# Mixture-of-experts stage: normalized rows and scaled rows made by ScalarE in place of VectorE

### Which function is being tuned?

```python
x = x + L0_attn(layernorm(x));  x = x + L0_ffn(layernorm(x));  x = x + L1_attn(layernorm(x))
x = x + L1_ffn(layernorm(x))

def L1_ffn(z):                                  # z: 8192 rows of 128
    for _ in range(2):                          # LOOPS
        z_norm = z * rsqrt(mean(z * z) + 1e-6) * norm_w
        scores = softmax(z_norm @ router_w)     # 8 experts
        top-2 of scores, divided by their sum + 1e-9, give cw
        mixed = sum_e cw[:, e] * ((silu(z_norm @ w1[e]) * (z_norm @ w3[e])) @ w2[e])
        z = z + mixed
    return z
```

### What does the change do?

In the first loop, z = (x - mean) * rstd is made by ScalarE as `Identity(x * scale + shift)`, with `scale` a copy of rstd and `shift` = -mean * rstd, both by VectorE. In both loops, the scaled rows xn = z * rstd are made by ScalarE at stages 14 to 17, two tiles in each, where VectorE made them at stages 16 and 17, four in each; `root` is a copy of rstd made by VectorE at stage 9. New semaphores `moments_ready` and `root_ready` hand these over.

```diff
             def side(k, s):          # scalar
+                t0 = tiles_of(k)
+                if s == 4 and k < GROUPS:
+                    act.wait_ge(moments_ready, k + 1)
+                    for t in range(IT):
+                        last = act.activation(z[:, t0 + t, :], x[:, t0 + t, :], ACT.Identity, bias=shift[:, t:t + 1],
+                                              scale=scale[:, t:t + 1])
+                    last.then_inc(z_ready, 1)
+                if s in (14, 15, 16, 17) and routes(k):
+                    if s == 14:
+                        act.wait_ge(root_ready, k + 1)
+                        if k >= 3:
+                            act.wait_ge(scattered[k % 3], 16 * 2 * IT * (k // 3))
+                        if k < GROUPS:
+                            act.wait_ge(z_ready, k + 1)
+                        else:
+                            act.wait_ge(added, k - GROUPS + 1)
+                    for t in range(2 * (s - 14), 2 * (s - 13)):
+                        last = act.activation(xn[:, k % 3, t, :], z[:, t0 + t, :], ACT.Copy, scale=root[:, t:t + 1])
+                    if s == 17:
+                        last.then_inc(xn_ready, 1)
...
                     if s == 4:       # vector
+                        if k >= 1:
+                            dve.wait_ge(z_ready, k)
+                        dve.tensor_copy(scale[:, :], rstd[:, :])
                         c.link(dve.tensor_tensor(var[:, :], var[:, :], rstd[:, :], ALU.mult))
-                        for t in range(IT):
-                            last = dve.tensor_scalar(zs[:, t, :], xs[:, t, :],
-                                                     mean[:, t:t + 1], rstd[:, t:t + 1], ALU.subtract, ALU.mult)
-                        last.then_inc(z_ready, 1)
-                        dve.wait_ge(z_ready, k + 1)
+                        dve.scalar_tensor_tensor(shift[:, :], mean[:, :], -1.0, rstd[:, :], ALU.mult, ALU.mult)\
+                           .then_inc(moments_ready, 1)
...
-                if s in (16, 17):
-                    if s == 16 and k >= 3:
-                        dve.wait_ge(scattered[k % 3], 16 * 2 * IT * (k // 3))
-                    for t in range(IT // 2 * (s - 16), IT // 2 * (s - 15)):
-                        last = dve.tensor_scalar(xn[:, k % 3, t, :], zs[:, t, :], rstd[:, t:t + 1], None, ALU.mult)
-                    if s == 17:
-                        last.then_inc(xn_ready, 1)
-                        dve.wait_ge(xn_ready, k + 1)
+                if s == 9:
+                    if k >= 1:
+                        dve.wait_ge(xn_ready, k)
+                    dve.tensor_copy(root[:, :], rstd[:, :]).then_inc(root_ready, 1)
```

More of the change, by code:

```diff
@@ L1042, in experts @@
         second = sb("second", [P, IT], F32)
+        scale, shift, root = (sb(name, [P, IT], F32) for name in ("scale", "shift", "root"))
         e2 = sb("e2", [P, IT], F32)
@@ L1088, in experts @@
         side_chain = sem("side_chain")
+        moments_ready, root_ready = sem("moments_ready"), sem("root_ready")
         def tiles_of(k):
```

### What does the profiler show before the change?

One profiled execution on the slowest core, in us unless ns is written; L12 is line 12 of the kernel. 1 busy time (PEld: TensorE's weight loads), 2 busy tenths in 40 slices (PEclk: granted clock), 3 DMA queues, 4 the chain that ended last, 5 costly groups with the idle time before them and its releaser, 6 DMA issues. The chain is left out here.

```text
span 2470.4 us, 46993 instructions
## 1 busy us (share of the span) xinstructions
PE 2060.4 (83%) x14679; PEld 1001.2 (41%) x14679; DVE 1905.6 (77%) x5670; ACT 1463.8 (59%) x3341; POOL 1218.2 (49%) x1708
## 2 busy tenths in 40 slices
PE   1799999999988887688988889886588899999992
PEld 0222222222222454344444444442355667666661
DVE  7599999999996776578777787784777777767655
ACT  0288888888888222276676666674255556555551
POOL 0533424343320000566665757663445777766776
PEclk9999999999999998599998999998699999999996
DMA  3432423223230950423233242331223344433453
GB/s 86 102 79 54 104 53 81 76 72 86 53 79 2 346 199 1 103 54 93 65 75 83 54 103 56 80 78 41 65 90 100 109 119 125 119 108 114 128 142 100
DMA packets 223650, 226.92 MB, mean 92 GB/s; under 512 B 33072, under 2 KB 186544, under 8 KB 223408
## 3 DMA queue, kind: packets, MB, share of 16 engines
q1 hardware_dynamic: 151760, 165.14, 25.1%
q0 software_dynamic: 16384, 33.59, 4.5%
q10 hardware_dynamic: 55264, 25.19, 3.6%
HBM read 96.48 MB, written 125.76 MB: 90 GB/s over the span
## 5 line engine op out<-in xcount | busy, mean ns | idle before, releaser
L618 ACT ACTIVATE l_PT<-l_ps 128x512 f32<-128x512 f32 (+2 forms) x1792 | 916.2, 568 | 319.7 <-PE l_ps L502 311.8
L698 DVE TENSOR_REDUCE l_nmax<-l_ps 128x1 f32<-128x512 f32 (+2 forms) x1280 | 777.8, 657 | 93.1 <-PE l_ps L483 62.7
L483 PE MATMUL l_ps<-KT,QT 48*128 48x512 bf16 (+3 forms) x2048 | 615.5, 356 | 105.0 <-DVE l_nmax L698 48.6
L502 PE MATMUL l_ps<-QT,KT 64*128 64x512 bf16 (+3 forms) x2048 | 570.1, 350 | 3.1 <-ACT l_PT L618 2.6
L518 PE MATMUL l_ps<-l_PT,vv 128*32 128x512 f32 (+3 forms) x4096 | 473.7, 536 | 16.2 <-POOL l_PT L814 12.0
L483 PEld LDWEIGHTS l_ps<-KT,QT 48*128 48x128 bf16 x2048 | 160.5, 95 | 633.1 <-DVE l_nmax L698 400.7
L695 DVE CUSTOM_DVE_ANT_0 l_thrown<-l_ps,mask 128x512 bf16<-128x512 f32 (+1 forms) x512 | 305.2, 619 | 118.2 <-PE l_ps L483 115.0
L1158 PE MATMUL moe_ps<-moe_w,moe_xinT 128*128 x638 | 340.0, 616 | 0.0
L1269 POOL DMA_INDIRECT rows_in<-moe_xn,moe_scat_idx x256 | 247.2, 966 | 163.3 <-DVE moe_scat_idx L1453 87.4
L1282 POOL DMA_INDIRECT moe_yg<-rows_out,moe_gat_idx x256 | 247.7, 968 | 79.7 <-issue 78.5
L1213 ACT ACTIVATE moe_xinT<-moe_ps,norm_w 128x128 f32<-128x128 f32 x319 | 116.7, 366 | 270.5 <-PE moe_ps L1170 183.8
(11 more groups left out here) (241 smaller groups left out, 3146.4 us busy)
## 6 DMA issues: line engine op xcount, KB each, us to landing
l_spread<-l_slots SPq DMA_DIRECT2D x128, 384.0 KB, 5.3
rows_in<-ffn_blank SPq DMA_DIRECT2D x4, 8192.0 KB, 48.3
QT<-l_spread SPq DMA_DIRECT2D x128, 192.0 KB, 4.6
KT<-l_spread SPq DMA_DIRECT2D x128, 192.0 KB, 5.3
moe_xin<-rows_in SPq DMA_DIRECT2D x319, 64.0 KB
rows_out<-moe_y ACTq DMA_DIRECT2D x319, 64.0 KB
x<-in_L_attn_x_dram SPq DMA_DIRECT2D x8, 512.0 KB, 7.2
QT<-l_mrows SPq DMA_DIRECT2D x256, 6.0 KB
```

Of the source, the lines that this page charges most:

```text
L483: mm = pe.matmul(ps[:, bank, n_keys * a:n_keys * (a + 1)], QT[rows, par, pair, i * P:(i + 1) * P], KT[rows, par, pair, 0:n_keys], start=Tr ...
L502: mm = pe.matmul(ps[:, bank, m * a:m * (a + 1)], KT[rows, own, pair, i * P:(i + 1) * P], QT[rows, own, pair, SEQ - m:SEQ], start=True, sto ...
L618: act.activation(weights_of(r, i, heads), ps[:, ring(S2, n - 2, k), 0:widths[i] * len(heads)], ACT.Exp, scale=scale).then_inc(exp_done, 1)
L698: dve.tensor_reduce(to, of, X_AXIS, ALU.max, negate=True).then_inc(s1_used, 1)
```

### How long did it take before?

| | before |
|---|---|
| median of 3 runs | 2475.4 us |
| the profiled execution's own time | 2472.15 us |
| its span, first to last instruction | 2470.4 us |
| mean granted TensorE clock | 0.937 |
| TensorE matmul busy | 2060.4 us (83%) |
| VectorE busy | 1905.6 us (77%) |
| ScalarE busy | 1463.8 us (59%) |
| GpSimd busy | 1218.2 us (49%) |

### What happened to the run time?

The edit cost 0.6% of the run time.

| | before | after |
|---|---|---|
| median of ten runs each | 2467.98 us | 2484.34 us |
| ratio after / before, 95% interval | | 1.006 (1.0045 to 1.0074) |
| the profiled execution's own time | 2472.15 us | 2485.78 us |
| its span | 2470.4 us | 2484.0 us |
| granted TensorE clock, mean | 0.937 | 0.936 |

The change costs 16.4 us between the medians. With seven more runs the kernel before has a median of 2467.98 us where the first three gave 2475.4. VectorE lost 36.4 us of work and ScalarE gained 56.1 us. All ratios go by the fast executions alone, which matters for one kernel: of the six executions with five operations more on VectorE, one took 3823.28 us and is left out.

A forecast was written before the change was run, and what follows sets the result against it. Once tiles run, TensorE was taken to bound the expert stage, with VectorE lagging in the first loop. Terms of -8 + 8 + 4 - 5 = -1 us gave 2474 us, range 2454 to 2491.

The forecast's parts named there:

- the two gains: First loop: xn taken off VectorE, -8 us, and VectorE starting its small operations sooner, perhaps -5 us.
- the price of z: First loop: z made by ScalarE instead of VectorE, with the hand-over, +8 us over eight groups.
- z stays on the chain, eight operations at 366 ns, +1 us in each of eight groups.: First loop: transposes wait for z; eight ScalarE operations take 2.9 us against 2.2, with hand-over +8 us in all.
- VectorE is what lags, so xn off it gains 8 us.: First loop: xn's removal counts in two groups ahead of the tiles and four beside, 1.3 to 1.7 us each.
- Two xn operations behind Exp and the burst of eight delay the tiles, +4 us.: First loop, ScalarE's order: xn after Exp's table load and z's eight operations delay tiles 0.7 us in six groups.
- VectorE, freed earlier, gives back 5 us.: First loop: VectorE, freed earlier in each group, starts its small operations sooner, perhaps -5 us.
- Slower if ScalarE stands waiting for a lagging VectorE, 2492 us.: First loop: ScalarE awaits VectorE's moments before z, tiles' copies queued behind, 3 us in six groups; no separate chance given.

### Why was the prediction partly right, and where it failed?

**What was forecast and what came.** The forecast was 2474 us, 1.4 us under the 2475.4 then known, most likely no change, from -8 (VectorE relieved of xn) +8 (z longer on ScalarE) +4 (tiles delayed behind ScalarE) -5 (VectorE free earlier). Measured were 2484.34 us against 2467.98, 16.4 us more: the two gains did not come, and the price of z was too low. The time lies inside the range of 2454 to 2491, but hardly by merit, as the upper end is 0.6% above the time then known and the kernel became 0.6% slower.

**The main cause.** In the first loop of the expert stage a step is a chain of latencies: norm statistics, moments, z, transposes, router, choice. Moving z to ScalarE makes z later, by 1.0 us for the longer making (3.2 us instead of 2.2 for eight tiles) and 0.3 us or more for the extra work on the moments, in each step. TensorE, which transposes z in the midst of its tiles, stands still for it: in the first 95 expert tiles, beside steps 2 to 7 of the first loop, it waited 13.8 us for z in place of 7.3, and the stretch took 17.3 us longer. With z alone moved, the kernel's time was 1.0072 times that before (1.0045 to 1.01). With everything left on VectorE and z only delayed there by five operations whose result nobody reads, some 1.3 us, it was 1.0064 (1.0051 to 1.0077), as much as with the whole change. With z halved between the two engines, so that it is ready 1.8 us after its start, it was 0.9986 (0.9976 to 0.9996). So the main cost is the time at which z is ready, not ScalarE's load. A smaller part is xn's: with xn alone moved it was 1.003 (1.0016 to 1.0043). The whole change has 1.006 (1.0045 to 1.0074), which z alone reaches within its interval.

**"z stays on the chain, eight operations at 366 ns, +1 us in each of eight groups."** Right in mechanism, and right in the size of z itself: 3.19 us in the chain against about 2.2. The kernel's loss was larger: with z alone moved the stage took 13.9 us longer in the traces (1.3 ahead of the tiles, 12.4 in the 95 tiles), not 8. The operations took 481 ns each, not 366, but they overlap at about 400 ns apiece. The row of 366 ns had its source in PSUM and no bias; with a scale alone and its source in SBUF one took 409 ns. By the Trainium skill's "ScalarE: Activation LUTs", Rules for kernel authors, an ACTIVATE with its bias as a pointer operand costs about 0.3 us and 0.83 ns per element, an estimate of 0.41 us for 128. In the trace that is near the 0.40 us apiece of eight in a row; one by itself, with scale and bias as operands, took 0.48 us. The same section advises VectorE for multiplications and additions. The run with all of z on ScalarE bears that out; the one with half of z there, the fastest of all, does not.

**What the price of z left out: TensorE's clock.** The forecast counted a microsecond of delay as a microsecond. In the 95 tiles beside the first loop the change cost 17.3 us, and 9.1 us of it is TensorE being busy longer with the same 1014 matmuls (184.37 us before, 193.51 after). The longer wait for z stretches TensorE's idle time, and with it the granted clock fell from 2.4 to 1.2 GHz in four of the six steps: in step 6 it was 1.00 until 0.7 us before z was there and 0.50 in the 5.8 us behind it, and a pair of matmuls took 1.71 us in place of 0.90. In these four steps TensorE had stood idle 2.6 to 2.8 us for z, in the other two 2.1 and 0.8. Over the stretch the clock was 0.90 instead of 0.94. With z delayed on VectorE alone TensorE was busy 7.0 us longer, with a clock of 0.91, and with z alone moved 3.7 us longer, with 0.92. With z halved it was 2.5 us less busy, with 0.95. The Trainium skill's "TensorE: Matmul & The Clock Gate", What's actually happening, says that the gate follows how busy the array has been lately; the fall late in the wait for z agrees.

**"VectorE is what lags, so xn off it gains 8 us."** This step failed. VectorE was busy 20.2 us less in these 95 tiles, and its wait for ScalarE's Silu grew from 15.3 to 54.3 us, so the work taken off it did not shorten the stretch. The row read for its lag, TensorE's wait of 53.1 us for VectorE's copy of y, spans both loops; in the 95 tiles it is 20.8 us, and it became 22.6. Ahead of the tiles, where the two steps run one by one, xn off VectorE did gain, 1.8 us with xn alone moved, of the 2.6 to 3.4 us counted there. Beside the tiles it gained nothing: from the router's scores to the chosen rows' positions a step took 14.6 us instead of 14.0, and VectorE's wait for Silu was 30.1 us; in the chain of waits xn stands between Exp with its table load and the Silu of the next tiles. With xn alone moved the kernel took 1.003 times its time before (1.0016 to 1.0043), where a gain of 8 us was forecast. Every run that took work off VectorE gave it to ScalarE, so what a lighter VectorE alone would be worth is not shown.

**"Two xn operations behind Exp and the burst of eight delay the tiles, +4 us."** The first half fits the 3.7 us that xn alone cost in these 95 tiles. The second, that the eight operations of z on ScalarE hold the tiles' copies back, found no support: with ScalarE only made to wait until VectorE's z is ready, which held it and the copies behind it for 20.8 us in six waits, nothing measurable was lost (1.0005, 0.9987 to 1.0024).

**"VectorE, freed earlier, gives back 5 us."** Failed. Ahead of the tiles VectorE, without z to make, waited longer for the router's scores, which hang on z: 8.3 and 8.1 us in the two steps in place of 5.2 and 5.3. Beside the tiles that wait stayed as it was (6.0 us before, 5.8 after); there its free time went into waiting for Silu, and the stretch grew.

**"Slower if ScalarE stands waiting for a lagging VectorE, 2492 us."** A slower end came, but not by this way: in the 95 tiles ScalarE stood 8.4 us for the moments, 1.8 at most at a time, where 3 us in each of six groups were counted, and a longer wait of this kind, tried alone, cost nothing. With ScalarE making z one stage later, so that the copies of one more tile go first, z came about 1 us later and the kernel was slower still, 1.0105 times its time before (1.0088 to 1.0122).

**The sum as measured.** In the profiled pair: -0.5 us ahead of the tiles, +17.3 in the 95 tiles of the first loop, +0.4 in the second loop's tiles, +0.8 at the end, 18.0 in all. The spans differ by only 13.6, since the stages ahead of this one, which the change doesn't touch, were 4.3 us shorter in the profile of after. Of the 17.3, 9.1 are TensorE's slower matmuls, and 8.2 are more idle time: 6.5 in the wait for z and most of the rest in the wait for the copy of y. z alone and xn alone cost 12.4 and 3.7 us in that stretch, 16.1 together.

Left open: with z alone moved the transposes of step 4 ran at full rate after TensorE had stood idle 2.6 us, and those of steps 5 and 6 after the same wait at a mean clock of 0.61 to 0.63, which no run explains. Open too is what the 3.3 us are that xn alone lost in the second loop and the full change did not: each rests on one trace, and this part took 431.5 to 433.7 us even in the five traces in which nothing of it was changed.

### What carries over to other kernels?

An engine that is busy 77% of a stretch, and is named in most waits, may still be bound by a chain of latencies that runs through it: before moving work off it, ask whether the moved result becomes ready earlier or later than now, since that prices the move. Where the result feeds TensorE, price the wait with the clock as well; here the slower matmuls were 9.1 of 17.3 us, and 3.7 of 12.4 with z alone moved. If a burst of short operations has to be moved, splitting it between the two engines (2464.6 us, against 2481.11 with all of it moved and 2467.3 before) keeps the result on time.

### What did the runs show of the hardware?

- ScalarE's Identity of 128x128 fp32 from SBUF, with scale and bias by row, took 478 ns median and 400 ns apiece in a row of eight; VectorE's operation for the same z, with mean and rstd by row, 339 ns and 270. With a scale alone ScalarE's Copy took 409 ns from SBUF and 368 from PSUM. The Trainium skill's "VectorE: DVE Perf Modes", on the TRN2 errata, lists a larger fixed cost for ScalarE from SBUF than from PSUM; the trace agrees.
- TensorE's granted clock fell to 1.2 GHz in 4.7 us of which 2.7 were idle, within a stretch in which TensorE was 84% busy (193.51 of 230.82 us). With z late by 1.3 us in eight steps, 10.4 us in all, through five more operations on VectorE in each, the whole stage took 17.2 us longer in the traces (765.6 against 748.4), and the kernel 1.0064 times its time before.
